# A four-layer graph network on one core: between the layers, a new order of the steps of a block, two biases inside the table, two normalizations from one measurement

## The diff under test

In every stage the order of the steps of a wave is now a list for VectorE and one for ScalarE, each entry with the number of waves by which a block lags there. In the first stage the lists give the order of before. In the second the transposition of a block comes three waves after its first step, where it came five waves after, and the third and fourth steps come a wave earlier. In the third stage transposition and product stand in the same wave as the normalization that feeds them. The bias of layer 1 and that of layer 3 are no longer added to the sums after the attention: each is split into three bf16 rows by six small VectorE operations at the start of the first and third stage, and three bf16 matmuls with one row of ones add it to every tile of the product. The third stage normalizes twice in line; the second mean and variance are now worked out from the first (mean 0, variance v / (v + eps)), and ScalarE writes both results from the same input.

```diff
@@ -190,6 +190,12 @@
+    m.var_pair = sb("norm_var_pair", [P, NODE_TILES, 2])
+    m.one_row = sb("one_row", [1, 1], BF16)
+    m.bias_parts = sb("bias_parts", [1, 3, F], BF16)
+    m.bias_rest = sb("bias_rest", [1, F])
+    m.inv_pair = sb("norm_inverse_pair", [P, NODE_TILES, 2])
+    m.root_pair = sb("norm_root_pair", [P, NODE_TILES, 2])
...
@@ -1810,6 +1816,54 @@
     chain(dve.scalar_tensor_tensor(out=y, in0=mean, scalar=-1.0, in1=r, op0=ALU.mult, op1=ALU.mult))
 
 
+def measure_pair(dve, chain, m, b, x):
+
+
+    j = tiles_of(b)
+    for k in range(BLK):
+        dve.bn_stats(m.moments[:, k, :], x[:, k, :])
+    chain(dve.engine_nop())
+    for k in range(BLK):
+        dve.bn_aggr(m.mean_var[:, b * BLK + k, :], m.moments[:, k, :])
+    chain(dve.engine_nop())
+    plain, second = m.mean_var[:, j, 1:2], m.var_pair[:, j, 1:2]
+    chain(dve.tensor_scalar(m.var_pair[:, j, 0:1], plain, 1e-5, None, ALU.add))
+    chain(dve.reciprocal(m.inv_pair[:, j, 0:1], m.var_pair[:, j, 0:1]))
+    chain(dve.tensor_tensor(second, plain, m.inv_pair[:, j, 0:1], ALU.mult))
+    chain(dve.tensor_scalar(second, second, 1e-5, None, ALU.add))
+    chain(dve.reciprocal(m.inv_pair[:, j, 1:2], second))
+
+
+def refine_pair(dve, chain, m, b):
+
+
+    j = tiles_of(b)
+    y, r = m.root_pair[:, j, :], m.inv_pair[:, j, :]
+    chain(dve.scalar_tensor_tensor(out=r, in0=y, scalar=-0.5, in1=y, op0=ALU.mult, op1=ALU.mult))
+    chain(dve.tensor_tensor(r, r, m.var_pair[:, j, :], ALU.mult))
+    chain(dve.scalar_tensor_tensor(out=r, in0=r, scalar=1.5, in1=y, op0=ALU.add, op1=ALU.mult))
+    chain(dve.scalar_tensor_tensor(out=m.root_pair[:, j, 0:1], in0=m.mean_var[:, j, 0:1], scalar=-1.0, in1=m.inv_pair[:, j, 0:1],
+                                   op0=ALU.mult, op1=ALU.mult))
+    chain(dve.tensor_tensor(m.inv_pair[:, j, 1:2], m.inv_pair[:, j, 1:2], m.inv_pair[:, j, 0:1], ALU.mult))
+    chain(dve.scalar_tensor_tensor(out=m.root_pair[:, j, 1:2], in0=m.mean_var[:, j, 0:1], scalar=-1.0, in1=m.inv_pair[:, j, 1:2],
+                                   op0=ALU.mult, op1=ALU.mult))
+
+
+def act_root_pair(act, m, b):
+    j = tiles_of(b)
+    return act.activation(m.root_pair[:, j, :], m.inv_pair[:, j, :], ACT.Sqrt)
+
+
+def act_normal_pair(act, m, b, x, out, again):
+    for k in range(BLK):
+        t = b * BLK + k
+        act.activation(out[:, k, :], x[:, k, :], ACT.Identity, bias=m.root_pair[:, t, 0:1], scale=m.inv_pair[:, t, 0:1])
+    for k in range(BLK):
+        t = b * BLK + k
+        last = act.activation(again[:, k, :], x[:, k, :], ACT.Identity, bias=m.root_pair[:, t, 1:2], scale=m.inv_pair[:, t, 1:2])
+    return last
+
+
 def act_root(act, m, b):
...
@@ -1856,7 +1910,8 @@
     chain(dve.tensor_tensor(heads(out, H), heads(src, H), over(inv.unsqueeze(3), [P, BLK, H, F // H]), ALU.mult))
 
 
-def node_stage(nc, m, H, w_ext, inp, steps, act_steps, merge=None, affine=None, w_res=None, self_loops=True):
+def node_stage(nc, m, H, w_ext, inp, steps, act_steps, merge=None, affine=None, w_res=None, self_loops=True, bias=None,
+               dve_order=(), act_order=()):
 
 
     half = H // 2
...
@@ -1915,26 +1970,38 @@
                     j = slice(b * BLK + lo, b * BLK + hi)
                     dve.tensor_tensor(low[:, j, :], out_part(b, n)[:, :, 0:F + H], middle[:, j, :], ALU.subtract).then_inc(thirds_known, 1)
 
-            for wave in range(TURNS + last + 3):
-                for i, step in enumerate(steps):
-                    b = wave - i
+            def turn(i, b):
+                if i:
+                    dve.wait_ge(act_done[i - 1], b + 1)
+                elif merge is not None and b == 0:
+                    merge(dve, chain, b)
+                elif merge is not None:
+                    dve.wait_ge(merged, b)
+                steps[i](dve, chain, b)
+                dve.engine_nop().then_inc(step_done[i], 1)
+
+            if bias is not None:
+                row, rest_row = m.weights[bias][0:1, 0:F], m.bias_rest[:]
+                chain(dve.memset(m.one_row[:], 1.0))
+                chain(dve.tensor_copy(m.bias_parts[:, 0, :], row))
+                chain(dve.tensor_tensor(rest_row, row, m.bias_parts[:, 0, :], ALU.subtract))
+                chain(dve.tensor_copy(m.bias_parts[:, 1, :], rest_row))
+                chain(dve.tensor_tensor(rest_row, rest_row, m.bias_parts[:, 1, :], ALU.subtract))
+                chain(dve.tensor_copy(m.bias_parts[:, 2, :], rest_row))
+                dve.engine_nop().then_inc(bias_split, 1)
+            for wave in range(TURNS + 4):
+                for what, lag in dve_order:
+                    b = wave - lag
                     if not 0 <= b < TURNS:
                         continue
-                    if i:
-                        dve.wait_ge(act_done[i - 1], b + 1)
-                    elif merge is not None and b == 0:
-                        merge(dve, chain, b)
-                    elif merge is not None:
-                        dve.wait_ge(merged, b)
-                    step(dve, chain, b)
-                    dve.engine_nop().then_inc(step_done[i], 1)
-                b = wave - last - 2
-                if 0 <= b < TURNS:
-                    if self_loops:
+                    if what == "scores":
                         scores(b)
-                    rest(b)
-                if b >= 1:
-                    lowest(b - 1)
+                    elif what == "rest":
+                        rest(b)
+                    elif what == "lowest":
+                        lowest(b)
+                    else:
+                        turn(what, b)
             dve.wait_ge(thirds_known, len(parts) * TURNS)
 
         @block.tensor
@@ -1949,9 +2016,14 @@
                 pe.wait_ge(copied, b + 1)
                 if b >= 2:
                     pe.wait_ge(thirds_known, len(parts) * (b - 1))
+                if b == 0 and bias is not None:
+                    pe.wait_ge(bias_split, 1)
                 lhs = [turned_sb[b % 2][:, k * P:(k + 1) * P] for k in range(BLK)]
                 for k in range(BLK):
-                    t = pe.matmul(out(b, k), lhs[k], w_ext[:], start=True, stop=True)
+                    t = pe.matmul(out(b, k), lhs[k], w_ext[:], start=True, stop=bias is None)
+                    if bias is not None:
+                        for i in range(3):
+                            t = pe.matmul(out(b, k)[:, 0:F], over(m.one_row[:], [1, P]), m.bias_parts[:, i, :], start=False, stop=i == 2)
                 t.then_inc(multiplied, 1)
                 if w_res is not None:
                     if b:
@@ -1968,15 +2040,7 @@
                     j = slice(b * BLK + lo, b * BLK + hi)
                     act.copy(middle[:, j, :], out_part(b, n)[:, :, 0:F + H]).then_inc(middle_taken, 1)
 
-            for wave in range(TURNS + last + 1):
-                for i, act_step in enumerate(act_steps):
-                    b = wave - i
-                    if 0 <= b < TURNS:
-                        act.wait_ge(step_done[i], b + 1)
-                        act_step(act, b).then_inc(act_done[i], 1)
-                c = wave - last - 1
-                if c < 0:
-                    continue
+            def turned_copy(c):
                 act.wait_ge(turned, c + 1)
                 if c >= 2:
                     act.wait_ge(residual if w_res is not None else multiplied, c - 1)
@@ -1985,6 +2049,8 @@
                 else:
                     gain, shift = affine
                     act.activation(turned_sb[c % 2], m.ps[0][:, 0:cols], ACT.Identity, bias=shift[:, 0:1], scale=gain[:, 0:1]).then_inc(copied, 1)
+
+            def table(c):
                 act.wait_ge(multiplied, c + 1)
                 for n, (lo, hi) in enumerate(parts):
                     j = slice(c * BLK + lo, c * BLK + hi)
@@ -1993,12 +2059,24 @@
                              out_part(c, n)[:, :, F + H:wide].rearrange("p j (q o) -> p j q o", o=2)).then_inc(tables, 1)
                 for n, (lo, hi) in enumerate(parts):
                     act.copy(high[:, c * BLK + lo:c * BLK + hi, :], out_part(c, n)[:, :, 0:F + H]).then_inc(high_taken, 1)
-                if c:
-                    middles(c - 1)
                 if w_res is not None:
                     act.wait_ge(residual, c + 1)
                     act.copy(m.x[:, tiles_of(c), :], m.ps[3][:, 0:cols].rearrange("p (k f) -> p k f", f=F)).then_inc(residual_taken, 1)
-            middles(TURNS - 1)
+
+            for wave in range(TURNS + 4):
+                for what, lag in act_order:
+                    b = wave - lag
+                    if not 0 <= b < TURNS:
+                        continue
+                    if what == "turned":
+                        turned_copy(b)
+                    elif what == "table":
+                        table(b)
+                    elif what == "middle":
+                        middles(b)
+                    else:
+                        act.wait_ge(step_done[what], b + 1)
```

(38 more changed lines are left out.)

## What the kernel has to compute

```python
def _layernorm(x, axis=-1, eps=1e-05):
    m = jnp.mean(x, axis=axis, keepdims=True)
    v = jnp.var(x, axis=axis, keepdims=True)
    return (x - m) / jnp.sqrt(v + eps)
...
# layer 1 (4 heads); alpha are the softmax weights of the edges of a node, self loop included: they add up to 1
h = (x @ W).reshape(n, H, C)
e = jax.nn.leaky_relu(a_s[src] + a_d[dst], 0.2)
out = jax.ops.segment_sum(h[src] * alpha[:, :, None], dst, num_segments=n)
out = out.reshape(n, H * C) + bias
y = layernorm(out) * ln_w + ln_b
return jnp.where(y >= 0, y, prelu_w * y)
...
# layer 2 (8 heads, edge weights, no self loops)
out = jax.nn.elu(agg) + og_x @ W_res
...
# layer 3 (4 heads)
h = layer_norm(x, ln1_g, ln1_b)
h = gat_conv(h, ...) + x          # gat_conv adds gat_b as layer 1 adds bias
hn = layer_norm(h, ln2_g, ln2_b)
return h + gelu(hn @ w1 + b1) @ w2 + b2
...
x = _layernorm(x + layer0(x)); x = _layernorm(x + layer1(x)); x = _layernorm(x + layer2(x)); x = _layernorm(x + layer3(x))
```

## The kernel as it stood

| what | value |
|---|---|
| median of 3 runs | 5687.24 us (5682.5 to 5692.76) |
| the profiled execution's own time | 5682.24 us |
| its span in the profile | 5680.5 us |
| granted TensorE clock, mean | 0.754 of full speed |
| busy: TensorE matmul, VectorE, ScalarE, GpSimd | 55%, 55%, 42%, 46% |
| 1021 to 1072 us (first stage): VectorE, ScalarE, GpSimd busy; granted clock | 26.64, 24.89, 24.61 us; 0.57 |
| 2500 to 2599 us (second stage) | 75.29, 39.67, 45.24 us; 0.60 |
| 4050 to 4145 us (third stage) | 66.04, 51.50, 35.84 us; 0.57 |
| 5600 to 5680 us (last stage, its end) | 35.24, 43.69, 14.84 us; 0.69 |

### One profiled run, no edit

One profiled execution on the slowest core, in us unless ns is written; L12 is line 12 of the kernel. 1 busy time (PEld: TensorE's weight loads), 2 busy tenths in 40 slices (PEclk: granted clock), 3 DMA queues, 4 the chain that ended last, 5 costly groups with the idle time before them and its releaser, 6 DMA issues. The chain is left out here.

```text
span 5680.5 us, 58600 instructions
## 1 busy us (share of the span) xinstructions
PE 3151.6 (55%) x16208; PEld 1949.4 (34%) x16208; DVE 3109.6 (55%) x9722; ACT 2409.3 (42%) x5229; POOL 2629.7 (46%) x2801
## 2 busy tenths in 40 slices
PE   1899879325565564643355555556323565555564
PEld 1344445114333343431233333333312343333343
DVE  5999845315454454581345555556813454454566
ACT  0888600224453444532344444445413444444453
POOL 4666420545545545317354554553173545545422
PEclk7999989557777777766677777777756777777786
DMA  2111134112222212102121222221021212222110
GB/s 77 62 82 82 82 111 187 48 38 47 48 48 48 51 45 47 38 12 64 36 48 46 49 49 47 49 48 35 6 62 35 50 45 46 49 46 47 44 26 24
DMA packets 127621, 298.58 MB, mean 53 GB/s; under 512 B 45412, under 2 KB 74972, under 8 KB 123712
## 3 DMA queue, kind: packets, MB, share of 16 engines
q0 software_dynamic: 74976, 155.58, 12.3%
q1 hardware_dynamic: 52320, 139.24, 7.4%
HBM read 241.28 MB, written 53.38 MB: 52 GB/s over the span
## 5 line engine op out<-in xcount | busy, mean ns | idle before, releaser
L1410 POOL DMA_INDIRECT work<-table,lane_src x2184 | 2067.2, 947 | 1888.1 <-PE psum L1564 951.6
L1449 ACT ACTIVATE work<-work,middle_node_number 128x384 f16<-128x384 f16 x1587 | 958.1, 604 | 1986.9 <-DMA work<-table,lane_src 922.1
L1507 PE MATMUL psum<-work 128*128 128x396 bf16 (+1 forms) x5850 | 1366.2, 381 | 705.8 <-issue 461.5
L1564 PE MATMUL psum<-work 128*128 128x136 f32 x4836 | 824.7, 338 | 995.2 <-DVE node_sums L1732 881.2
L1732 DVE TENSOR_TENSOR node_sums<-node_sums,psum 128x136 f32 x2418 | 561.0, 294 | 1439.2 <-remote 870.3
L1564 PEld LDWEIGHTS psum<-work 128*128 128x128 f32 x4836 | 776.9, 241 | 1074.3 <-issue 959.9
L1507 PEld LDWEIGHTS psum<-work 128*128 128x128 bf16 x5850 | 625.8, 109 | 1302.4 <-issue 772.4
L1452 ACT ACTIVATE work<-work 128x384 bf16<-128x384 f16 x1587 | 829.3, 523 | 50.4
L716 PE MATMUL psum<-work 128*128 128x448 f16 x2100 | 457.3, 356 | 33.5 <-issue 30.3
L745 DVE TENSOR_SCALAR work<-work 128x400 f16<-128x400 f16 x1568 | 462.7, 318 | 2.9 <-PEq L663 2.9
L767 POOL TENSOR_SCALAR work<-work 128x128 f16<-128x128 f16 x392 | 322.6, 823 | 263.3 <-PE psum L782 204.4
(11 more groups left out here) (360 smaller groups left out, 2543.5 us busy)
## 6 DMA issues: line engine op xcount, KB each, us to landing
counts<-work SPq DMA_DIRECT2D x14, 2800.0 KB, 8.2
work<-counts SPq DMA_DIRECT2D x14, 2800.0 KB
work<-table,lane_src POOLq DMA_INDIRECT x2184
work<-spread SPq DMA_DIRECT2D x78, 256.0 KB
work<-masks SPq DMA_DIRECT2D x78, 128.0 KB
work<-source_rows SPq DMA_DIRECT2D x39, 192.0 KB
spread<-node_sums SPq DMA_DIRECT2D x4, 896.0 KB
table<-work SPq DMA_DIRECT2D x10, 330.0 KB
```

Of the source, the lines that this page charges most:

```text
L1410: pool.indirect_dma_start(m.ring[:, s % SLOTS, 0:F + H], None, m.d_table[H], bass.IndirectOffsetOnAxis(ap=m.src[:, s:s + 1], axis=0)).then ...
L1449: act.activation(away, rows_of(g, u), ACT.Abs, bias=m.low_tile[:, hi:hi + 1]).then_inc(far_known, 1)
L1507: mm = pe.matmul(aid_banks[:, k, 0:3 * (F + H)], hot_of(g, u)[:, k * P:(k + 1) * P], m.all_thirds[:, :, hi, 0:F + H], start=(hi == 0), sto ...
L1564: pe.matmul(sum_slot(s), m.onehot[b % 2][:, s % U, :], m.ring[:, s % SLOTS, :], start=True, stop=True).then_inc(product, 1)
```

## Measured

New time over old: 1.0023, so close to no change.

The changed kernel takes 5701.84 us (median, 5687.14 to 5715.45), the kernel before 5688.21 us (5676.94 to 5700.69) in the same comparison: ratio 1.0023, 95% interval 1.0015 to 1.0032. That is 8.5 to 18.2 us slower by the interval, 13.6 us by the medians. The profiled execution of the change took 5717.5 us, longer than each of the 21 that make up the median; its span is 5715.7 us.

What follows compares the result with a forecast made beforehand. The prediction took the bound to be five blocks passing through VectorE, ScalarE and TensorE in line, in four short stretches of one core. Its terms, 10 - 3 + 11 - 2.5 = 15 us more, gave 5702 us, range 5686 to 5714.

Steps and rivals of the forecast that it cites:

- the four terms: The four stages between attention layers: first 10 us more, second 3 less, third 11 more, last 2.5 less.
- First stage: Layer 1 bias in the table: 15 bf16 matmuls a block at 0.12 us, plus 1.3 us of split; 10 us more.
- Second stage: First table some 20 us sooner, but VectorE's last block sets the end; last copy 3 us sooner.
- Third stage: Close order puts ScalarE's steps in line, 16.3 us a block; last product near 4144 us against 4133.5, 11 us more.
- Last stage: The additions of the bias ahead of the loop go: 2.5 us less.
- The rival of the prediction: TensorE's clock high, bias 0.8 us a block, second stage gives 10 us back: about 5682 us; no separate chance given.

Runs made afterwards that it cites:

- a second comparison: The changed kernel, unaltered, measured again against the kernel before on the chip used for the pause: 5704.87 us against 5684.88, ratio 1.0029.
- A pause of 42.0 us: Kernel before plus 36 VectorE fills of an unused row ahead of the first and the third stage: 5733.37 us against 5684.88, ratio 1.0076.

## Review

### Why the prediction was right in the time, and not in its terms

The time (5702 us forecast, 5701.84 measured) and the direction were right, and so were the signs of the four terms behind it. Their sizes were not, and that the time came out to a fraction of a microsecond is luck, as the sum below shows.

**The main cause.** The bias in the table makes TensorE's product longer, and ScalarE waits for every product. Before, it waited 2.72 us for a block; with the change 6.06 us, in the first stage. With the biases put back on VectorE and everything else of the change kept, the first stage took 47.7 us in place of 65.6, the third 85.1 in place of 105.7, and the kernel was as fast as before (ratio 0.9996, 0.9986 to 1.0005). With the bias alone on the kernel before it was slower than before by ratio 1.0042 (1.0026 to 1.0059). The new orders and the shared measurement don't make up for it. The granted clock of the first stage fell too, from 0.57 to 0.50, but a first stage without the bias took 47.70 us at 0.50 and 47.85 us at 0.57, so the clock is not the cause.

**First stage: the term that was mis-sized.** The prediction took 15 bf16 matmuls of 0.12 us for a block, 1.8 us, and so 10 us for the stage with the splitting of the bias into three rows. Measured were 3.34 us a block and 17.7 us for the stage: the five waits for a product grew by 16.5 us in sum, and the split took 1.5 us (1021.49 to 1022.96), with GpSimd at rest. The matmuls were sized well: with one bf16 row of the bias added in place of three the wait fell from 6.06 to 4.99 us, 0.107 us for each. What was missing is 0.35 us a tile that comes with any bias matmul between two f32 products. The trace shows it as weight loads that no longer lie close: 0.25 us of idle time before the bias weights and 0.20 us before the next f32 weights, where all ten loads of a block had run in one chain of 2.31 us. Why the loads stand apart was not separated further, and grouping the bias matmuls behind all five products wasn't tried. The Trainium skill, "TensorE: Matmul & The Clock Gate", section "Step-by-step: what each phase is for", says that weight loads can be pulled ahead of matmuls in flight when they don't conflict in rows or go to the background buffer. The loads before the change agree with that: their chain of 2.31 us runs beside the matmuls of 2.63 us. Whether such a conflict makes the two idle gaps of the changed kernel, no run shows.

**Second stage: right sign, too small.** Forecast were 3 us less, since the first table comes sooner but VectorE sets the pace up to the last block; measured were 7.9 less (93.0 us). The first table came 22 us sooner, as forecast (some 20). Measured from the start of the stage to ScalarE's last copy of a product, the new order with the addition kept on VectorE gave 1.7 us (94.3 to 92.7), the missing addition under the order of before 5.8 us (88.6), and both 7.8 us (86.5), so the two nearly add up and the larger part is the addition. The prediction names no gain from it in this stage. In the kernel before, the five additions of the bias took 6.7 us of VectorE there, two of them 2.12 us each and the other three 0.82 or 0.83. The whole stage took 100.0 us with the bias alone, 1.0 less than before and not more, because ScalarE stood idle for 4.71 us in its last block in that one trace, for a reason that is open.

**Third stage: the mechanism right, the bias too small.** It was forecast that transposition, product and two table loads stand in line on ScalarE in each wave, 16.3 us a block; the copies of the product follow each other at 17.4 us. The stage grew by 19.5 us in place of 11. The missing 8.5 us have three places, of some 3, 4 and 2 us. The first copy of a product came 30.5 us after the start of the stage where 27.3 were forecast, since the split took 4.2 us and not 1.3. From there each block took 1 us more than forecast: its bias matmuls cost 3.34 us and not 1.8, and the rest was 0.5 us shorter (14.0 us a block with the biases back on VectorE). And the prediction's own working loses 2 us: four blocks of 16.3 us after 4081 end at 4146 us and not at 4144. Taken apart by runs: the shared measurement gives 6.3 us (79.9 us with the order of before and the biases on VectorE), the close order takes 5.2 back (85.1), the bias adds 20.6 (105.7). Of these 16.7 are the products, by 3.34 us a block, and some 4 the split, which here runs beside GpSimd's additions. This is the split in the changed kernel's timeline of VectorE:

```profile
4072.82 0.06 DVE L1985 MEMSET one_row<- 1x1 bf16 x1 [1.84 <-PEq L149]
4072.91 1.56 DVE L1986 CAST bias_parts<-w_L_gnn_gat_b 1x128 bf16<-1x128 f32 x1
...
4075.13 1.58 DVE L1989 TENSOR_TENSOR bias_rest<-bias_rest,bias_parts 1x128 f32<-1x128 f32 x1
...
4077.00 0.86 DVE L1890 TENSOR_TENSOR node_sums<-node_sums 128x680 f32<-128x680 f32 x1
```

It lasts 4.2 us up to the first addition of the sums; two of its operations take 1.56 and 1.58 us for a row of 128 elements.

**Last stage.** 2.5 us less were forecast for the additions of the bias that go, 4.0 and 6.6 measured in two traces. Before, the five additions took 6.6 us of VectorE in sum.

**The sum.** Forecast were 10 - 3 + 11 - 2.5 = 15.5 us, put as 15; the traces give 17.7 - 7.9 + 19.5 - 4.0 = 25.3 and in a second trace 22.9, while the clocked difference was 13.6 us (8.5 to 18.2) and in a second comparison 20.0 us (9 to 23). The terms missed by +7.7, -4.9, +8.5 and -1.5 us, which leaves some 10 us that did not cancel. They don't show in the time because the clocked difference stayed below that of the stages. The layers between them took 4314.9 us in the trace before and 4325.1 and 4326.3 us in the two of the change, so the two profiled executions of the first comparison lie 35 us apart and not 13.6; and single executions of the changed kernel spread over 28 us, more than the effect. A pause of 42.0 us in the same two stages lengthened the kernel by 48.5 us (35 to 52), so no large part of what a stage loses comes back in the layers. Why the first comparison stays 7 us or more below the 25.3 us of the stages is open.

**The rival of the prediction.** It had TensorE at its high clock in the stages, with the bias at 0.8 us a block, and 10 us less from the second stage. The granted clock was 0.50 in the first and the third stage, the 1.2 GHz level, and the second stage gave 7.9 us, so this way was closed. The clock was 0.57 and 0.56 before. By the prices that the prediction names (5 x 0.8 + 1.3 in the first stage, 5 x 1.0 less than its 11 in the third), this way adds up to 5.3 - 10 + 6 - 2.5 = -1.2 us, so 5686 us and not 5682.

### What to carry to other kernels

A bias added by matmul is not free where another engine waits for that product: size it by that wait, and count what matmuls set in between cost the products beside them (here 0.35 us a tile, beside 0.107 us for each matmul), not only their own columns. What the addition on VectorE costs has to be sized in the same way: taking it away brought the last product of the second stage 5.8 us sooner, but the matmuls in its place cost the first and the third stage some 18 and 21 us. A closer order of steps brings the first result sooner, but the stage ends with the last one: with the shared measurement kept, the looser order of the third stage had its first product 13 us later and was still 5.2 us shorter. There a block's transposition ran beside the next block's normalization, where the close order waits 1.42 us for it, and only two of ScalarE's table loads fell between the first copy of a product and the last, where the close order has seven. How much each of the two gives was not separated by a run.

### What the runs showed of the hardware that was not expected

- A weight load of one row and 128 bf16 columns took 110 ns (median of 150), no less than one of 128 rows (98 ns, the median at L722, in the layer ahead of the first stage). The Trainium skill, "TensorE: Matmul & The Clock Gate", section "LDWEIGHTS (loading the stationary operand)", says the columns set it and the rows don't matter; the trace agrees.
- One f32 product of two passes takes 0.76 us from its start to that of the bias matmul behind it when bf16 matmuls surround it, while ten passes in a row took 2.63 us, 0.53 us for two. The granted clock was 0.50 in both.
- Two VectorE operations on a single row took 1.56 and 1.58 us beside GpSimd's additions in the third stage, and 0.21 and 0.28 us in the first, where GpSimd did nothing. In the third stage they ended at 4074.47 and 4076.71 us, about 0.1 us after the GpSimd additions that ran beside them (4072.79 to 4074.40 and 4074.91 to 4076.57).
- The same stage took the same time on two chips (the first stage with the bias on VectorE 47.85 and 47.66 us), while the attention layers between the stages took 4315 and 4406 us.
